# Point-cloud attention kernel: raw positions in the score operand, first-layer convolution in two column tiles with fillers, marks and weight loads elsewhere

**Profile.** One profiled execution on the slowest core, in us unless ns is written; L12 is line 12 of the kernel. 1 busy time (PEld: TensorE's weight loads), 2 busy tenths in 40 slices (PEclk: granted clock), 3 DMA queues, 4 the chain that ended last, 5 costly groups with the idle time before them and its releaser, 6 DMA issues.

```text
span 398.7 us, 18843 instructions; the slowest of 8 cores (388.6 to 398.7 us)
## 1 busy us (share of the span) xinstructions
PE 320.7 (80%) x8386; PEld 198.6 (50%) x8386; DVE 276.6 (69%) x840; ACT 202.4 (51%) x427; POOL 195.1 (49%) x242
## 2 busy tenths in 40 slices
PE   0051127939999999999899899999999979998995
PEld 0041125737654555555459656556455543345454
DVE  4889989805677989777577656776677747566463
ACT  2036507204566676766652547767576762135241
POOL 6019205004997999987100498988789510102000
PEclk9999998888998999999999999999899999999999
DMA  7097030490000000000085000000000109106030
GB/s 137 2 231 192 2 99 14 108 300 20 4 5 3 6 6 3 5 5 3 4 258 91 3 3 5 5 5 5 4 5 6 30 8 362 55 1 213 2 107 7
DMA packets 15441, 23.16 MB, mean 58 GB/s; under 512 B 4128, under 2 KB 7680, under 8 KB 15360
## 3 DMA queue, kind: packets, MB, share of 16 engines
q1 hardware_dynamic: 13552, 20.60, 17.4%
q10 hardware_dynamic: 1808, 1.35, 1.7%
HBM read 19.77 MB, written 0.08 MB: 50 GB/s over the span
## 4 chain that ended last, share of the span: by engine, by line
PE 67%; DVE 12%; issue 6%; ACT 2%; DMA 2%; POOL 0%; SPq 0%; DVEq 0%; ACTq 0%
PE conv_ps L1044 11%; PE conv_ps L1054 11%; PE turned_ps L999 8%; PE scores_ps L983 7%; PE weighed_ps L1028 7%; PE weighed_ps L927 6%; PE conv_ps L916 4%; PE weighed_ps L1137 4%; PE conv_ps L1049 2%; PE scores_ps L916 2%; DMA work<-key_scratch 1%; DVE w_qkv L1395 1%; PE scores_ps L973 1%; DVE marks_area L1514 1%; PE weighed_ps L1262 1%
## 5 line engine op out<-in xcount | busy, mean ns | idle before, releaser
L505 POOL TENSOR_TENSOR work<-work 128x480 f16<-128x480 f32 (+1 forms) x88 | 91.4, 1059 | 56.6 <-ACT work L657 53.8
L727 ACT ACTIVATE work<-weighed_ps 128x480 f32<-128x480 f32 (+1 forms) x88 | 45.2, 566 | 35.3 <-PE weighed_ps L1028 35.3
L669 ACT ACTIVATE work<-turned_ps 128x1024 f16<-128x1024 f16 (+1 forms) x44 | 44.5, 1012 | 24.0 <-PE turned_ps L999 24.0
L519 POOL TENSOR_TENSOR work<-work 128x256 f16<-128x256 f32 (+1 forms) x44 | 29.2, 663 | 39.8 <-ACT work L686 39.7
L1044 PE MATMUL conv_ps<-work,w_nb 128*128 128x480 f32 x84 | 46.4, 635 | 1.3 <-issue 1.1
L1054 PE MATMUL conv_ps<-work,w_nb 128*128 128x480 f32 x84 | 45.4, 622 | 1.2 <-ACT work L727 0.7
L1611 DVE TENSOR_REDUCE mx<-scores_ps 128x16 f32<-128x192 f32 (+1 forms) x44 | 15.4, 351 | 39.5 <-PE scores_ps L983 39.3
L927 PE MATMUL weighed_ps<-parts,marks_area 128*128 128x64 f16 x1024 | 35.3, 202 | 6.4 <-issue 6.2
L1028 PEld LDWEIGHTS weighed_ps<-work 30*128 30x128 f16 x2784 | 24.6, 91 | 29.9 <-issue 29.1
L479 POOL TENSOR_SCALAR w_qkv<-work,kcol 128x896 bf16<-128x896 f32 (+2 forms) x8 | 19.7, 2478 | 38.6 <-DVE kcol L1383 21.4
L927 PEld LDWEIGHTS weighed_ps<-parts,marks_area 128*128 128x128 f16 x1024 | 34.7, 104 | 6.7 <-issue 6.2
(11 more groups left out here) (298 smaller groups left out, 541.5 us busy)
## 6 DMA issues: line engine op xcount, KB each, us to landing
w_qkv<-w_q SPq DMA_DIRECT2D x2, 2048.0 KB, 16.6
marks_area<-w_o SPq DMA_DIRECT2D x2, 2048.0 KB, 12.0
work<-key_scratch SPq DMA_DIRECT2D x4, 512.0 KB, 6.0
work<-feats SPq DMA_DIRECT2D x32, 64.0 KB, 3.2
w_up_area<-w_a SPq DMA_DIRECT2D x1, 2048.0 KB, 8.4
w_qkv<-w_a SPq DMA_DIRECT2D x1, 2048.0 KB, 8.9
w_qkv<-w_k SPq DMA_DIRECT2D x1, 1024.0 KB, 7.4
w_qkv<-w_v SPq DMA_DIRECT2D x1, 1024.0 KB, 12.3
```

What stands on the lines that cost most here:

```text
L505: ins = pool.tensor_tensor(over(G["d"][:, slot, g, 32 * first:], [[32, n], [K, GROUP], [1, K]]), over(G["sorted_t"][:, 0, g, at:], [[GROUP ...
L669: act.activation(G["dt"][:, t % 3].rearrange("p a c -> p (a c)")[:, 0:n], turned_ps[:, 0, :].bitcast(F16)[:, 0:n], ACT.Copy).then_inc(turn ...
L727: ins = act.activation(over(G["u"][:, par, q, :], [[ROWS, STRIPS], [ROWS * STRIPS, tiles(t)], [1, ROWS]]), over(weighed_ps[:, 0, ROWS * TI ...
```

**Timings so far.**

- median of 3 runs: 407.54 us (400.5, 407.54, 420.08)
- the profiled execution's own time: 400.5 us
- span of the profiled core (slowest, core 3): 398.7 us
- spans of the eight cores: 388.6 to 398.7 us
- mean granted TensorE clock of the profiled core: 0.972
- PE, DVE, ACT, POOL busy: 320.7, 276.6, 202.4, 195.1 us
- chain that ended last: PE 67%, DVE 12%, issue 6%, ACT 2%, DMA 2%
- first loop, about: 97 to 200 us
- second loop, about: 225 to 330 us

**Reference program.**

```python
def _get_graph_features(feats, inds_list, perm, W_lin, b_lin, k=10):
    center = feats[:, :, None, :]
    for inds in inds_list:                      # 4 orders of the 1024 points
        neigh = gather(feats, inds)             # a window of 10 in that order
        gf = concat([broadcast(center), neigh - center], axis=-1)
    allf = stack(per_method, axis=-1)[..., perm]
    x = allf.reshape(B * N, k, 2 * C * 4)       # C = 64
    x16 = x.astype(float16).astype(float32)
    qh = x16.reshape(B * N, k, nheads, 64)
    scores = einsum('bihd,bjhd->bhij', qh, qh) / 8
    attn = softmax(scores)
    out = einsum('bhij,bjhd->bihd', attn, qh)
    return out @ W_lin.T + b_lin                # 128 channels

g1 = _get_graph_features(f0, inds_list, perm1, W_lin1, b_lin1)
h1 = lrelu(instance_norm(W_conv1 @ g1))         # 64 output channels
feats1 = h1.max(axis=-1)
g2 = _get_graph_features(feats1, inds_list, perm2, W_lin2, b_lin2)
h2 = lrelu(instance_norm(W_conv2 @ g2))         # 128 output channels
feats2 = h2.max(axis=-1)
# then a third convolution over [feats, feats1, feats2], causal attention
# over 64 tokens and a routed feed-forward part with top 16 of 64 experts
```

**Change tried.**

- Scores: the window operand ("shared") now holds a copy of the neighbours' positions in the sorted features, without the centre taken off, and the two rows with the shift from one point to the next are gone. The query operand ("d") still has the centre taken off and is written by one GpSimd instruction for both pairs of heads, packed in 30 rows a group. Since each row of attention weights sums to 1, what is now too much in the weighed sum is the centre itself, and it is taken off in the folded centre weights (`wl_less`).
- First layer's convolution: 64 output channels, so the 480 columns are done as two halves of 240, one in the low 64 columns of the array and one in the high 64, with results on partitions 0 to 63 and 64 to 127. ScalarE's move, the maximum and the statistics then run on 128 partitions and 240 elements. Statistics of the two sides are exchanged before the aggregate, and the maxima are put in order when feats1 is written.
- Two filler products of 512 columns stand ahead of each convolution in steps 1 to 19 of the first layer; the fillers of the first four steps are 6, 3, 8, 6 instead of 5, 7, 10, 8.
- The marks of the second layer's first two products are written after those of the first layer's last and not in the loop; one of the two has an area of its own.
- The loads of w_k and w_v go out right after the first centres, that of the first w_q part after the first layer, and that of the first half of w_a after the second layer.

```diff
@@ -35,7 +35,8 @@
 TRAVEL_BITS = 4

 EARLY_MARKS = 5
-EARLY_LATER = 3
+MARKS_BEFORE = (1, 2, 3, 4, 6, 6, 8, 8)
+MARKS_FREE = (0, 0, 1, 2, 3, 0, 5, 4)

 KEY_EXPONENT = 64
@@ -65,6 +66,7 @@
 HALF = 16
 SLOTS = 3
 SHARED = GROUPS * 32 + HALF
+OWN = GROUPS * ROWS + 2
 DRAIN = 3
 BATCH = GROUP * GROUPS
 COLS = BATCH * K
@@ -74,11 +76,17 @@
 STEPS = 1 - (FIRST - N) // BATCH
 LAST = N - FIRST - (STEPS - 2) * BATCH
 NPAD = FIRST + (STEPS - 1) * BATCH + GROUP
-assert SINGLES == HALF_WINDOW + 2 and WINDOW + GROUP - 1 <= HALF and LAST % GROUP == 0 and HALF_WINDOW + N + HALF_WINDOW + 6 + BATCH >= NPAD + WINDOW
+SIDE = BATCH // 2
+FIRST_LOW = FIRST - SIDE
+LAST_HIGH = LAST - SIDE
+FIRST_AT = SIDE - FIRST_LOW
+MIDDLE = STEPS // 2
+assert SINGLES == HALF_WINDOW + 2 and WINDOW <= HALF and LAST % GROUP == 0 and HALF_WINDOW + N + HALF_WINDOW + 6 + BATCH >= NPAD + WINDOW
 ALL_STEPS = B * STEPS

-WARM_UP_LAYER = ((5,7,10,8),(5,7,10,8))
+WARM_UP_LAYER = ((6,3,8,6),(6,3,8,6))
+FILLERS = (2, 0)
 WARM_UP_DRAIN = ((3,0,20), (3,0,3))
 WARM_UP_RANK = (12, 0)

...
+
+
+        follows = [rows_of(flat(w_up_area).bitcast(BF16)[:, 0:NB * N]),
+                   rows_of(flat(w_qkv)[:, KC * CHUNK:2 * KC * CHUNK].bitcast(BF16)[:, 0:NB * N])]
+        marks_early = rows_of(flat(w_up_area).bitcast(F16)[:, 0:NB * N])

         def marks_of(n):
-            return marks[:, n % 2]
+            return marks_early if n == METHODS + 1 else marks[:, n % 2]
         w_down = flat(marks_area)[:, 0:KC * QUARTER].rearrange("p (k n) -> p k n", n=QUARTER)
         normed = T["wide"][:, 0:N]
         low_part = T["wide"][:, 0:N]
...
@@ -335,17 +346,12 @@
             return bank[4 + b] if L == 0 else bank[6 + b]

-        def shared_differences(eng, t):
+        def shared_positions(eng, t):
             slot, first, at = t % SLOTS, SINGLES if t == 0 else 0, start(t)
             n = GROUPS - first
-            eng.tensor_tensor(
+            return eng.tensor_copy(
                 over(G["shared"][:, slot, 0, HALF + 32 * first:], [[SHARED, PAIRS], [32, n], [1, WINDOW]]),
-                over(G["sorted_t"][:, 0, 0, at:], [[S_WIDTH, PAIRS], [GROUP, n], [1, WINDOW]]),
-                over(G["centre_t"][:, 0, 0, at:], [[NPAD, PAIRS], [GROUP, n], [0, WINDOW]]), ALU.subtract)
-            return eng.tensor_tensor(
-                over(G["shared"][:, slot, 0, HALF + 32 * first + WINDOW:], [[SHARED, PAIRS], [32, n], [1, GROUP - 1]]),
-                over(G["centre_t"][:, 0, 0, at:], [[NPAD, PAIRS], [GROUP, n], [0, GROUP - 1]]),
-                over(G["centre_t"][:, 0, 0, at + 1:], [[NPAD, PAIRS], [GROUP, n], [1, GROUP - 1]]), ALU.subtract)
+                over(G["sorted_t"][:, 0, 0, at:], [[S_WIDTH, PAIRS], [GROUP, n], [1, WINDOW]]))

         def piece_of(piece):
@@ -363,6 +369,22 @@

         def conv_bank(t):
             return turned_ps[:, 0, :] if t == ALL_STEPS - 1 else conv_ps[:, 0, :]
+
+
+        def sides(L, t):
+            low, high, whole = slice(0, C), slice(C, P), slice(0, P)
+            if L:
+                return [(whole, points(t))]
+            if t == 0:
+                return [(low, FIRST_LOW), (high, SIDE)]
+            if t == STEPS - 1:
+                return [(low, SIDE), (high, LAST_HIGH)]
+            return [(whole, SIDE)]
+
+
+        def finish_halves(L):
+            width = N // 2 if L else SIDE * MIDDLE
+            return [feats2[:, 0, width * half:width * (half + 1)] for half in range(2)]

         def tiles(t):
@@ -420,20 +442,16 @@

                     query_weights(2)
                     centres_copied(0)
+                    raw = w_qkv[:, 0:KC, :]
+                    sp.dma_start(raw[:, :, 0:KV], w_k.rearrange("(k p) n -> p k n", p=P)).then_inc(qkv_weights_loaded[0], 16)
+                    sp.dma_start(raw[:, :, KV:2 * KV], w_v.rearrange("(k p) n -> p k n", p=P)).then_inc(qkv_weights_loaded[0], 16)
             sp.dma_start(cos[:], cos_d).then_inc(token_constants_loaded, 16)
             sp.dma_start(sin[:], sin_d).then_inc(token_constants_loaded, 16)
             sp.dma_start(causal[:], causal_d).then_inc(token_constants_loaded, 16)
             sp.dma_start(own_cols[:], own_d).then_inc(token_constants_loaded, 16)

-            sp.wait_ge(later_summed, JOBS)
-            sp.wait_ge(earlier_counted, JOBS)
-            raw = w_qkv[:, 0:KC, :]
-            sp.dma_start(raw[:, :, 0:KV], w_k.rearrange("(k p) n -> p k n", p=P)).then_inc(qkv_weights_loaded[0], 16)
-            sp.dma_start(raw[:, :, KV:2 * KV], w_v.rearrange("(k p) n -> p k n", p=P)).then_inc(qkv_weights_loaded[0], 16)
+            sp.wait_ge(weighed, ALL_STEPS)
             query_weights(1)
-
-            sp.wait_ge(weighed, ALL_STEPS)
-            sp.dma_start(w_up_area[:], w_a[:, 0:CHUNK].rearrange("(k p) n -> p k n", p=P)).then_inc(up_weights_loaded, 16)
             sp.dma_start(w_route[:], w_r.rearrange("(k p) n -> p k n", p=P)).then_inc(router_loaded, 16)
             centres_copied(1)

@@ -445,6 +463,7 @@
                 first = KC * half
                 sp.dma_start(marks_area[:, first:first + KC, :],
                              w_o[:, CHUNK * half:CHUNK * (half + 1)].rearrange("(k p) n -> p k n", p=P)).then_inc(out_weights_loaded, 16)
+            sp.dma_start(w_up_area[:], w_a[:, 0:CHUNK].rearrange("(k p) n -> p k n", p=P)).then_inc(up_weights_loaded, 16)

             sp.wait_ge(qkv_projected, 4)
             sp.dma_start(w_qkv[:, UP_CHUNKS:2 * UP_CHUNKS, :], w_a[:, CHUNK:N].rearrange("(k p) n -> p k n", p=P)).then_inc(up_weights2_loaded, 16)
@@ -461,7 +480,7 @@
...
@@ -499,15 +518,14 @@
                         pool.wait_ge(sorted_moved_by_dve, 3 * (L + 1))
                     first = SINGLES if t == 0 else 0
                     n, at = GROUPS - first, start(t)
-                    for g in range(PAIRS):
-                        if t == 0 and g:
-                            pool.wait_ge(sorted_moved_by_dve, 3 * L + 1)
-                        ins = pool.tensor_tensor(
-                            over(G["d"][:, slot, g, 32 * first:], [[32, n], [K, GROUP], [1, K]]),
-                            over(G["sorted_t"][:, 0, g, at:], [[GROUP, n], [1, GROUP], [1, K]]),
-                            over(G["centre_t"][:, 0, g, at:], [[GROUP, n], [1, GROUP], [0, K]]), ALU.subtract)
+                    if t == 0:
+                        pool.wait_ge(sorted_moved_by_dve, 3 * L + 1)
+                    ins = pool.tensor_tensor(
+                        over(G["d"][:, slot, 0, ROWS * first:], [[OWN, PAIRS], [K, GROUP * n], [1, K]]),
+                        over(G["sorted_t"][:, 0, 0, at:], [[S_WIDTH, PAIRS], [1, GROUP * n], [1, K]]),
+                        over(G["centre_t"][:, 0, 0, at:], [[NPAD, PAIRS], [1, GROUP * n], [0, K]]), ALU.subtract)
                     if t != 1:
-                        ins = shared_differences(pool, t)
+                        ins = shared_positions(pool, t)
                     ins.then_inc(differences_ready, 1)

                 def step(t, par, b):
...
@@ -635,8 +650,11 @@

             def method_out(L, i, half=None):
                 m, done = METHOD_ORDER[L][i], 2 * (METHODS * L + i)
-                if L and i == 0:
-                    act.wait_ge(sorted_turned, 6 * L)
+                if i == 0:
+                    if L:
+                        act.wait_ge(sorted_turned, 6 * L)
+                    else:
+                        act.wait_ge(later_summed, JOBS)
                 first, n = (half, 1) if half is not None else (0, 2)
                 act.wait_ge(method_permuted, done + first + n)
                 flat, blocks = sorted_pts[:].rearrange("p a b -> p (a b)"), NB * HEADS // 2
@@ -712,11 +730,11 @@

                 def deviations(b):
                     act.wait_ge(finish_link, 5 * (B * L + b) + 1)
-                    act.activation(small[0:M, b:b + 1], mv[0:M, b, 1:2], ACT.Sqrt, bias=eps[0:M]).then_inc(channel_deviation, 1)
-                    half = feats_out[L][0:M, b, 512:1024]
+                    act.activation(small[:, b:b + 1], mv[:, b, 1:2], ACT.Sqrt, bias=eps[:]).then_inc(channel_deviation, 1)
+                    half = finish_halves(L)[1]
                     act.wait_ge(finish_link, 5 * (B * L + b) + 4)
-                    act.activation(half, half, ACT.Identity, bias=small[0:M, 8 + b:9 + b],
-                                   scale=small[0:M, 6 + b:7 + b]).then_inc(second_half_scaled, 1)
+                    act.activation(half, half, ACT.Identity, bias=small[:, 8 + b:9 + b],
+                                   scale=small[:, 6 + b:7 + b]).then_inc(second_half_scaled, 1)

                 def u_out(t, par, q):
@@ -734,15 +752,14 @@
                     act.wait_ge(convolved, base + t + 1)
                     if base + t >= 1:
                         act.wait_ge(convolved_used, base + t)
-                    n = points(t)
-                    if t == 0:
-                        act.activation(G["h"][0:M, 0:SINGLES * K].rearrange("p (n i) -> p n i", i=K),
```

(193 more changed lines are left out.)

59 lines of the change are left out of this document (32 added, 27 removed).

**Effect.** The changed kernel takes 407.64 us (median of 12 runs, 403.51 to 420.02) where the kernel before takes 403.25 us (median of 14 runs, 395.65 to 420.08).

What follows compares the result with a forecast made beforehand. TensorE was taken to pace both loops, GpSimd right behind. Terms -13 - 5 - 2 + 1 - 0.5 = -19.5 us took 400.5 us to 381 us; with the median above the profiled execution, 384 us was predicted, range 374 to 394 us.

Steps and rivals of the forecast that it cites:

- the column tiles run side by side: First loop's convolution: half-width tiles side by side take some 0.45 us where 1.00 us stood, 1.1 us off a step.
- TensorE's step becomes 3.4 us: First loop: tiles save 1.1 us, the centre's halves 0.1 us, two fillers give back 0.45 us; about 3.4 us results.
- GpSimd, at about 3.5 us, the likely pace: First loop: GpSimd loses the small instruction and the contention, keeps about 3.5 us a step and becomes the likely pace.
- 3.75 us a step with the gaps: First loop: a step with gaps takes 3.75 us for 4.41 us, about 13 us less over 20 steps.
- the permutation gives 5 us back: Permutation: TensorE's 6.15 us wait in the last product, during weight loads of 4 MB, shrinks; 5 us expected back.
- the added marks cost 1 us of that: Permutation: the 16 rows of marks added there may cost 1 us of the 5 us gained.
- fewer fillers in the first steps save 2 us: Ahead of the steps: fillers fall from 30 to 23 in each loop, about 1.5 us a loop; 2 us in all may show.
- The exchange of statistics and the reordering: End of the first layer: exchanging statistics and reordering cost 1 us.
- The rival named for the other side, 410 us: Tiles do not overlap, fillers are pure cost, moved loads stall other stages, clock lower: 410 us; slower was given 0.02.

**Why the prediction was wrong.**

The main cause of the slowdown: with the convolution in two column tiles, TensorE streams its float32 products for 1.12 us of a step (0.56 us a pair of tiles, fillers 0.54 us besides) where it streamed them for 2.00 us, and its granted clock from 95 to 197 us falls from 0.98 to 1.00 on all eight cores to 0.68 to 0.83. A step of the first loop takes 3.79 us at full clock, but 5.76 us at half clock, and 18 of the layer's 22 steps (from step 3 to step 21) took 88.0 us where they had taken 78.1 us (medians of four cores). With the division and its fillers alone taken back and every other part of the change left in, the clock was 0.96 to 0.99, the 18 steps took 77.9 to 80.8 us, and the kernel took 0.9895 of the time before the change (0.977 to 1.002) where the full change takes 1.017 (1.011 to 1.023).

The forecast said that the column tiles run side by side and take 0.45 us where 1.00 us stood. They do run side by side, but take 0.56 us. The Trainium skill, "TensorE: Matmul & The Clock Gate", Part 3 on packing small matmuls, says that products in different column tiles run at the same time; the trace agrees, with four instructions of 240 columns in 0.56 us where two of 480 took 1.00 us.

The forecast said that TensorE's step becomes 3.4 us and GpSimd, at about 3.5 us, the likely pace. TensorE's step at full clock was 3.79 us and still set the pace: 0.22 us of the difference is the two tile pairs, some 0.1 us the fillers (0.54 us for 0.45 us), and the rest short waits within the step. GpSimd fell to 1.89 + 0.50 + 0.64 = 3.03 us, so it was overestimated by 0.5 us, and that had no effect.

The forecast said 3.75 us a step with the gaps, 13 us less over 20 steps. This is the step that failed, and it failed on the clock: all durations were taken at full clock, and two fillers were booked as a cost and not as a sign of what the loop now lacked. What the runs showed in its place is 9.9 us more over 18 steps. At full clock throughout, 18 steps would have been 18 x 3.79 = 68.2 us and the gaps; before, they were 18 x 4.13 = 74.3 us and 3.8 us of gaps. So even without the clock the 18 steps had some 6 us to give and not the 12 us of the forecast. The loss adds up: between steps 3 and 21 a core ran 40 us at the lower level on average, which is 7 steps of 5.76 us, each 1.97 us dearer. As an estimate from these rows, 68.2 + 13.8 us and the 4.0 to 7.0 us that TensorE stood idle make 86 to 89 us, for 88.0 us measured.

The falls of the clock came after stalls of TensorE, and with the divided convolution a stall cost the clock far more often. With the divided convolution the clock fell 33 times on the eight cores between steps 3 and 21, each time with 0.36 to 1.82 us of idle time in the 5 us ahead. Before the change it fell once there, for 3.4 us, though the cores had stalls of up to 1.19 us; undivided again it fell twice, for 3.4 us each, with stalls of up to 1.24 us. In the 80 us from 105 us on, TensorE was idle for 1.7 to 4.2 us before the change and for 2.2 to 4.8 us with the convolution undivided again, at clocks of 0.98 to 1.00, and for 4.0 to 6.8 us in the changed kernel, at 0.69 to 0.83. So the changed kernel stood somewhat more as well, but idle time alone does not decide: 4.8 us of it went with a clock of 1.00 on an undivided core, 4.0 us with 0.69 on a divided one.

What keeps the clock down once it has fallen is not idle time. With the divided convolution and no fillers it fell once between steps 3 and 21 on each core and stayed down to the end of the layer; on core 5 TensorE's records show no idle time at all in 30 us of that, at a clock of 0.50.

How much of the array the products fill had no effect: with all columns streamed over 64 of the array's 128 columns the clock was 0.96 to 0.99. With half of the convolution's columns left out, over the full array and with two fillers, it fell to 0.77 to 0.92; but that kernel also stood idle for 4.8 to 9.2 us of the 80 us, so it does not show by itself that streaming time is what counts.

Fillers do not buy it back. With none the clock was 0.55 to 0.58 and the 18 steps took 85.9 us; with two it was 0.68 to 0.83 and they took 88.0 us; with four 0.82 to 0.94 and 88.3 us (medians of eight cores). Four bring the full-clock step to 4.22 us, above the 4.13 us of the undivided convolution.

The forecast said that the permutation gives 5 us back once the loads of 4 MB are gone. It gave 6.1 us: the stall without a shown cause, 2.6 to 6.7 us by core, is no more, and the permutation took 27.3 us for 33.4 us. That the loads were its cause fits, with a DMA share of 0.97 on core 3 while TensorE stood (82 to 88 us) and 0.01 at this place (76 to 90 us) after, but no run moved the loads alone.

The forecast said that the added marks cost 1 us of that. The way from the permutation's last product to the first scores grew from 3.0 to 6.0 us. On core 5, 1.45 us of that is VectorE coming late to its first copy, since the last row of marks is still being written (the copy starts 1.73 us after TensorE's last marks product, where it was 0.28 us), and the rest lies between that copy and the first scores (4.25 us for 2.76 us), among the points that stand alone: VectorE's subtraction of 140 elements took 1.88 us beside GpSimd's new one of 960 elements. With GpSimd's in two instructions again the way was 5.2 us in the median. In five cores the subtraction then started ahead of GpSimd's and took 0.35 us, and only the copy behind it was held; in the other three it took 1.10 us and the way stayed at 6.1 us. The Trainium skill, "GPSIMD Engine Reference", section 8, says that GpSimd shares its SBUF interfaces with VectorE and contends with VectorE's instructions that have two SBUF inputs; the trace agrees, with 1.88, 1.10 and 0.35 us for one and the same instruction. In the changed kernel TensorE waited 2.90 us here, and the next steps ran at half clock (8 fillers in 3.45 us).

The forecast said that fewer fillers in the first steps save 2 us. Nothing was saved: steps 0 to 3 took 13.5 us for 13.2 us, since they now begin at half clock. The exchange of statistics and the reordering were priced at 1 us. From the last step to the second permutation both kernels take 15.4 us, and the kernel with the convolution undivided again, which has neither, 14.7 us, so some 0.7 us fits. The forecast's sum has a single +1 us in it, though the marks and the exchange are priced at 1 us each.

Sum by stages, on medians of four cores: -6.1 in the permutation, +3.0 from there to the loop, +0.3 and +9.9 in the first loop, +1.1 in the second permutation, +0.7 from there to the second loop, and +0.1 and -0.3 in that make +8.7 us, and the permutation starts 0.9 us later, for a cause that was not looked for. The ratio of the timed runs, 1.017 of 403.25 us, is 6.9 us; the 2.7 us between the two are not accounted for. The rival named for the other side, 410 us, had a lower clock in it, but as an afterthought behind tiles that would not overlap and moved loads that would stall other stages. The tiles overlapped and the permutation gained, so that its number lies near the measured one is luck.

Open: with four fillers the long products of a step stream for about as long as before the change (1.12 us of tiles and 0.97 us of fillers for 2.00 us), and the clock is still 0.82 to 0.94, with 24 falls between steps 3 and 21. So it is shown that the division brings the clock down, and not that streaming time is the measure of it. Whether a float16 filler counts for less than a float32 product, or its place in the step matters, was not tried. Open too is what the stalls are that stand ahead of the falls, and why the longest of a core are 1.3 to 1.6 us in the changed kernel and 0.5 to 1.2 us before it.

**What to carry to other kernels.**

Where TensorE is the engine that is always busy, read its granted clock by stretch before a change that shortens its products, and price the step at both levels: here 3.79 us and 5.76 us a step, against 4.13 us at a clock that held. A saving of 0.34 us a step turned into a loss of 0.55 us. Look also for stalls of TensorE: the same loop with longer products went through them at full clock. Take time from small products, waits and other engines first; here the loop kept its clock only with the long undivided products, even with half of their output unused.

**What the runs showed that was not expected.**

- In 30 us without any idle time in TensorE's records the clock was 0.50: a full busy row is no proof of a full clock.
- Each of the 33 falls of the clock between steps 3 and 21 of the changed kernel came after a stall, the least with 0.36 us of idle time, while the kernel before had stalls of up to 1.19 us there and one fall.
- Products on 64 of 128 columns held the clock at 0.96 to 0.99 as those on all 128 did.
- One GpSimd instruction of 960 elements in place of two of 480 (1.89 us where the two took 2.02 to 2.39 us) held a VectorE instruction of 140 elements for 1.88 us.
- GpSimd's copy of 384 elements from float32 to float16 took 0.50 us where its subtraction of as many took 0.88 to 0.92 us.
